# Causal quadratic attention with fused projections and FFN: output matmuls in half rows for two heads, fill in groups of 8

## The diff under test

Half-row outputs for two heads, and whole groups of fill.

A tile's outputs become two halves. In the first half head m (0 or 1) uses rows 0 to 63 of its tile and the other head uses rows 64 to 127, side by side, each into its own bank; in the second half they change places. Every second tile `turn_about` flips m, so that tiles h-1 and h finish their second halves one behind the other with the arrangement that follows. Between first and second halves stand a tile's scores and, where due, a group of fill; the second halves wait on `s_turn`, which the last closing first half raises, since both halves add into the same banks. The last three tiles of a stage keep the full-row form. A fill group is issued whole (8 matmuls of a projection, the 8 transposes, the 4 or 5 of block sums); `drive` allows a group when the fill owed has reached 16 units in an open place, 6 at a changeover and 2 at the start of a pair. `NU` (buffers of squares) goes from 4 to 6, `WRING` (slots for streamed weights) from 7 to 5. The block sums and `step` now have their rows in both row halves. `outputs_ready` collects the waits.

```diff
--- before.py
+++ after.py
@@ -29,14 +29,16 @@
 INV1024 = 1.0 / 1024.0
 INV127 = 1.0 / 127.0
 
-NU = 4
+NU = 6
 LOOK = 3
 NB = 6
-STEP_US = 0.86
+STEP_US = 0.66
+SWITCH_US = 0.2
+BUNCH = 8
 SLOT_US = 0.215
 QRING = 8
 NX1 = 4
-WRING = 7
+WRING = 5
 VB = 130
 VROW = NP * VB
 SUM_DOWN = 2.0 ** -11
...
@@ -106,10 +108,10 @@
         bank["held"][b] = n
         return n, b
 
-    def matmuls(n, total, per=2, unit=None):
-        for i in range(0, total, per):
-            o.add(o.tensor, "fill", n, i, min(i + per, total))
-            yield per if unit is None else unit
+    def matmuls(n, total, cost):
+
+        o.add(o.tensor, "fill", n, 0, total)
+        yield cost
 
     slast = set()
     evac = set()
...
@@ -127,15 +129,13 @@
 
     def proj_v(c, tt, half):
         n, b = begin("V", c, tt, half)
-        yield from matmuls(n, NCH)
+        yield from matmuls(n, NCH, 8)
         o.add(o.vector, "values", c, tt, half)
 
     def block_sums(c):
         for part in range(3):
             n, b = begin("S", c, part)
-            yield from matmuls(n, 4)
-            if c:
-                o.add(o.tensor, "fill", n, 4, 5)
+            yield from matmuls(n, 5 if c else 4, 4)
             o.add(o.vector, "sums", c, part)
 
     ring_order = [(c, w, j) for c in range(2, QC) for w in ("K", "Q") for j in range(NP)]
...
@@ -212,12 +214,39 @@
 
             at(10.0 if c == 0 else 5.5, invert)
 
-        for g in range(first, last + LOOK):
-            if g < last:
-                scores(g)
-            if g - LOOK >= first:
-                outputs(g - LOOK)
-            yield 1
+        def half(g, is_first, closes):
+            o.add(o.tensor, "half", g, turn_about[0], is_first, closes)
+
+        for j in range(first, last + LOOK):
+            h = j - LOOK
+            if h < first:
+                scores(j)
+                yield 1, "open"
+                continue
+            run_until(lambda: h in masked)
+            if j >= last:
+                o.add(o.tensor, "outputs", h)
+                ended(h)
+                yield 1, "start"
+                continue
+            i, n = tiles[h][2], tiles[h][3]
+            if i == 0:
+                scores(j)
+                yield 1, "start"
+                half(h, True, False)
+            else:
+                closes = i % 2 == 1 or i == n - 1 or j == last - 1
+                half(h, True, closes)
+                scores(j)
+                yield 1, "cross" if closes else "open"
+                if closes:
+                    turn_about[0] = 1 - turn_about[0]
+                    if i % 2:
+                        half(h - 1, False, False)
+                    half(h, False, False)
+                    ended(h)
+
+    turn_about[0] = 0
 
     mm2 = set()
     turned = set()
...
@@ -354,12 +383,18 @@
                 yield from post(c - 1, [it])
 
     def drive(main, steps, fill, total):
+
+
         given = 0.0
+        done = 0
         live = True
-        for i, _ in enumerate(main):
+        for n, place in main:
+            done += n
             clock["now"] += STEP_US
             run_later()
-            while live and given < total * (i + 1) / steps:
+            room = {"open": 2 * BUNCH, "cross": BUNCH - 2, "start": 2}[place]
+            bunch = False
+            while live and total * done / steps - given >= room:
                 w = next(fill, None)
                 if w is None:
                     live = False
...
@@ -367,6 +402,9 @@
                     given += 0.01
                     break
                 else:
+                    if not bunch:
+                        clock["now"] += SWITCH_US
+                        bunch = True
                     given += w
                     clock["now"] += SLOT_US * w
                     run_later()
...
@@ -787,24 +830,58 @@
                                       start=True, stop=True, tile_position=(r, 0))
             m.then_inc(s_scores, 1)
 
-        def outputs(g):
+        def outputs_ready(g):
             c, p, i, n, subs, cols, diag = tiles[g]
-            u = ub[g % NU]
             if diag:
                 lane.wait_ge(s_mask, nth["mask", g])
             else:
                 lane.wait_ge(s_square, g + 1)
+            for kt, qo, w, col in subs:
+                lane.wait_ge(s_values, nth["values", kt // 4, kt % 4, p // 4])
             if i == 0:
-                k = c * NP + p
                 lane.wait_ge(s_sums, 3 * (c + 1))
-                for ab in range(2):
-                    if k:
-                        lane.wait_ge(s_spill_b if ab else s_spill_a, k)
-                    base = p * VB + ab * 2
-                    tensor.matmul(oab[:, ab * 512: ab * 512 + 512], bs[c % 2][:, base: base + 128], step,
-                                  start=True, stop=False)
+                if c * NP + p:
+                    lane.wait_ge(s_spill_a, c * NP + p)
+                    lane.wait_ge(s_spill_b, c * NP + p)
+
+        def constants(c, p, m):
+
+            for r, ab in ((0, m), (64, 1 - m)):
+                base = p * VB + ab * 2
+                tensor.matmul(oab[:, ab * 512: ab * 512 + 512], bs[c % 2][r:r + 64, base: base + 128],
+                              step[r:r + 64, :], start=True, stop=False, tile_position=(r, 0))
+
+        def outputs_half(g, m, is_first, closes):
+
+
+            c, p, i, n, subs, cols, diag = tiles[g]
+            u = ub[g % NU]
+            if is_first:
+                outputs_ready(g)
+                if i == 0:
+                    constants(c, p, m)
+            else:
+                lane.wait_ge(s_turn, turned[0])
             for j, (kt, qo, w, col) in enumerate(subs):
-                lane.wait_ge(s_values, nth["values", kt // 4, kt % 4, p // 4])
+                for r, ab in ((0, m), (64, 1 - m)):
+                    base = kt * VROW + p * VB + ab * 2
+                    mm = tensor.matmul(oab[:, ab * 512 + qo: ab * 512 + qo + w], vx[r:r + 64, base: base + 128],
+                                       u[r:r + 64, ab * 512 + col: ab * 512 + col + w], start=False,
+                                       stop=(not is_first and i == n - 1 and j == len(subs) - 1),
+                                       tile_position=(r, 0))
+            if not is_first:
+                mm.then_inc(s_outputs, 1)
+            elif closes:
+                mm.then_inc(s_turn, 1)
+                turned[0] += 1
+
+        def outputs(g):
+            c, p, i, n, subs, cols, diag = tiles[g]
+            u = ub[g % NU]
+            outputs_ready(g)
+            if i == 0:
+                constants(c, p, 0)
+            for j, (kt, qo, w, col) in enumerate(subs):
                 for ab in range(2):
                     base = kt * VROW + p * VB + ab * 2
                     m = tensor.matmul(oab[:, ab * 512 + qo: ab * 512 + qo + w], vx[:, base: base + 128],
...
@@ -941,8 +1024,8 @@
                 lane.wait_ge(s_outputs, outputs_done[(c - 1) * NP - 1])
             vector.tensor_copy(dst[:, lo:hi], bk[:, 0:hi - lo]).then_inc(s_sum_hi, 1)
             lane.wait_ge(s_sum_hi, nth["sums", c, part])
-            vector.tensor_tensor(dst[64:128, lo:hi], bk[64:128, 0:hi - lo], dst[64:128, lo:hi],
-                                 ALU.subtract).then_inc(s_sums, 1)
+            vector.scalar_tensor_tensor(dst[:, lo:hi], dst[:, lo:hi], c_rest, bk[:, 0:hi - lo],
+                                        ALU.mult, ALU.add).then_inc(s_sums, 1)
 
         def mask(g):
             diag = tiles[g][6]
...
@@ -1115,13 +1198,12 @@
     tri2 = np.ascontiguousarray(np.concatenate([tri, tri], axis=1))
     identm = np.eye(128, dtype=np.float16)
     sel = np.zeros((128, 192), np.float16)
-    sel[:, 64] = SUM_DOWN
-    sel[:, 128] = SUM_DOWN
+    sel[:, 64:161:32] = SUM_DOWN
     fold = np.zeros((128, 128), np.float16)
     step = np.zeros((128, 512), np.float16)
-    for r in (0, 64):
-        fold[r:r + 5, 0] = 1.0
-        fold[r:r + 5, 64] = 1.0
+    for r in (0, 32, 64, 96):
+        if r < 64:
+            fold[r:r + 5, 0::32] = 1.0
         step[r, :] = 0.5 / SUM_DOWN
         for i in range(1, 4):
             step[r + i, 128 * i:] = 0.5 / SUM_DOWN
```

More of the change, by code:

```diff
@@ L161, in plan @@
     buf = {}
+    turn_about = [0]
     def attention(c):
@@ L183, in scores, with ended @@
                 masked.add(g)
-        def outputs(g):
+        def ended(g):
             c, p, i, n, subs, cols, diag = tiles[g]
-            run_until(lambda: g in masked)
-            o.add(o.tensor, "outputs", g)
             if i == n - 1:
                 finish(c * NP + p)
+                return True
+            return False
         def finish(k):
@@ L277, in turn @@
         n, b = begin("T", t)
-        yield from matmuls(n, NCH, 4, 1)
+        yield from matmuls(n, NCH, 2)
         turned.add(t)
@@ L476, in build_nc @@
     c_eps = consts[:, 1:2]
+    c_rest = consts[:, 2:3]
     def st(i):
@@ L495, in build_nc @@
     s_filled, s_scores, s_outputs = sem("filled"), sem("scores"), sem("outputs")
```

(9 more changed lines are left out.)

## What the kernel has to compute

```python
# per core: x is 2048 x 1024, 16 heads of 64
q = proj(Wq) * d ** (-0.5); k = proj(Wk); v = proj(Wv)
s = einsum('bhqd,bhkd->bhqk', q, k)
attn = where(causal, 1.0 + s + 0.5 * s * s, 0.0)
o = einsum('bhqk,bhkd->bhqd', attn, v)
o = o / (sum(attn, -1) + EPS)
x = layernorm(x + o.transpose(0, 2, 1, 3).reshape(b, t, dim) @ Wo.T)
# int8 row quantization, integer matmul with weight_q, scales, bias
x = layernorm(x + quantized_matmul(x, weight_q, weight_scale) + bias)
```

## Baseline

| | |
|---|---|
| time, median of 3 | 691.82 us (687.77 to 698.49) |
| profiled execution | 690.04 us, span of its slowest core 688.5 us |
| TensorE matmul busy | 575.2 us, 84% |
| VectorE busy | 339.4 us, 49% |
| ScalarE busy | 368.1 us, 53% |
| GpSimd busy | 76.0 us, 11% |
| L848 squares, 288 | 301.6 us |
| L810 output matmuls, 640 | 170.6 us |
| L784 score matmuls, 640 | 110.7 us |
| mean granted TensorE clock of that core | 0.948 |

### Its profile

The page is one execution under the profiler, slowest core; times in us unless marked ns, Lnnn a source line. Parts: engine busy times, 40 slices in busy tenths (PEclk is TensorE's granted clock), DMA queues, the critical chain, the costliest instruction groups (busy, mean ns, idle before and its releaser), DMA issues.

```text
span 688.5 us, 9679 instructions; the slowest of 8 cores (678.7 to 688.5 us)
## 1 busy us (share of the span) xinstructions
PE 575.2 (84%) x2809; PEld 213.5 (31%) x2809; DVE 339.4 (49%) x755; ACT 368.1 (53%) x417; POOL 76.0 (11%) x124
## 2 busy tenths in 40 slices
PE   1988998962998997989999989899888998975573
PEld 0333443420333332323333333333222232232231
DVE  0234456621587665424766544432453254375865
ACT  0000443330555664446777767679888898932221
POOL 9000012232122111122000000010000000000000
PEclk9999999995899999999999999999998999998777
DMA  8996356656328223565312020241000000016003
GB/s 147 168 151 103 46 88 116 100 133 137 61 73 167 54 87 99 86 163 121 60 27 47 24 85 25 85 155 31 15 18 17 24 23 25 24 69 199 1 0 123
DMA packets 31075, 54.69 MB, mean 79 GB/s; under 512 B 9136, under 2 KB 9136, under 8 KB 31024
## 3 DMA queue, kind: packets, MB, share of 16 engines
q0 software_dynamic: 14976, 31.46, 25.5%
q1 hardware_dynamic: 16048, 22.61, 11.1%
HBM read 61.13 MB, written 8.52 MB: 101 GB/s over the span
## 4 chain that ended last, share of the span: by engine, by line
PE 55%; DMA 17%; DVE 8%; issue 8%; ACT 6%; SPq 2%; POOL 2%; DVEq 0%; ACTq 0%; POOLq 0%
PE oab L810 16%; PE ps L784 10%; PE fb L695 10%; PE fb L743 6%; PE fb L767 6%; DMA wv_sb<-wv 5%; DMA zscr<-rz 5%; PE fb L707 4%; ACT u L848 4%; DMA rzb<-zscr 3%; DMA zg<-osb 2%; DMA zg<-x 2%; PE oab L804 2%; ACT osb L854 1%; DVE fb L1045 1%
## 5 line engine op out<-in xcount | busy, mean ns | idle before, releaser
L848 ACT ACTIVATE u<-ps,consts 128x1024 f16<-128x1024 f32 (+1 forms) x288 | 301.6, 1066 | 170.7 <-PE ps L784 166.8
L810 PE MATMUL oab<-u,vx 128*128 128x512 f16 (+3 forms) x640 | 170.6, 357 | 2.1 <-DVE u L952 2.0
L784 PE MATMUL ps<-qT,kT 64*128 64x512 f16 (+3 forms) x640 | 110.7, 359 | 3.9 <-ACT u L848 3.9
L743 PE MATMUL fb<-wo_sb,slot 128*128 128x512 f16 x256 | 72.3, 402 | 27.4 <-POOL slot L651 11.9
L952 DVE SCALAR_TENSOR_TENSOR u<-u,cst_sb 128x256 f16<-128x256 f16 (+1 forms) x96 | 50.3, 527 | 85.1 <-ACT u L848 84.5
L767 PE MATMUL fb<-wf_sb,xqT 128*128 128x512 f16 x256 | 69.5, 402 | 8.1 <-DMA wf_sb<-wf 2.3
L695 PE MATMUL fb<-slot,wr 128*128 128x512 f16 x256 | 70.5, 392 | 5.0 <-DVE bs L944 2.5
L707 PE MATMUL fb<-wv_sb,slot 128*128 128x512 f16 x256 | 64.2, 383 | 6.1 <-DMA wv_sb<-wv 3.3
L784 PEld LDWEIGHTS ps<-qT,kT 64*128 64x128 f16 x640 | 28.5, 93 | 125.8 <-issue 125.2
L810 PEld LDWEIGHTS oab<-u,vx 128*128 128x128 f16 x640 | 40.0, 98 | 63.6 <-issue 52.1
L860 ACT ACTIVATE junk<-x 128x1024 int8<-128x1024 f32 x32 | 33.7, 1055 | 34.4 <-DVE x L983 18.9
(11 more groups left out here) (70 smaller groups left out, 455.4 us busy)
## 6 DMA issues: line engine op xcount, KB each, us to landing
rzb<-zscr SPq DMA_DIRECT2D x64, 128.0 KB, 3.0
x<-x_tok POOLq DMA_DIRECT2D x16, 512.0 KB, 5.7
out<-x SPq DMA_DIRECT2D x16, 512.0 KB, 3.2
slot<-xT POOLq DMA_DIRECT2D x16, 256.0 KB, 9.9
wr<-wk POOLq DMA_DIRECT2D x16, 256.0 KB, 5.4
wr<-wq POOLq DMA_DIRECT2D x16, 256.0 KB, 4.2
osb<-osb SPq DMA_DIRECT2D x28, 128.0 KB, 2.3
wk_sb<-wk POOLq DMA_DIRECT2D x8, 256.0 KB, 18.4
```

The costliest lines, as they stand in the source:

```text
L743: m = tensor.matmul(bk[:, :], slot[O_SLOT[c]][:, p * 512 + tt * 128: p * 512 + (tt + 1) * 128], wo[:, (half * NCH + p) * 512:(half * NCH + ...
L784: m = tensor.matmul(pt[:, ab * 512 + col: ab * 512 + col + w], kT[r:r + 64, p * T + kt * 128: p * T + (kt + 1) * 128], qT[r:r + 64, at + q ...
L810: m = tensor.matmul(oab[:, ab * 512 + qo: ab * 512 + qo + w], vx[:, base: base + 128], u[:, ab * 512 + col: ab * 512 + col + w], start=Fal ...
L848: scalar.activation(dst, src, AF.Square, bias=c_rs, scale=RSQRT2).then_inc(s_square, 1)
```

## On the chip

The kernel now needs 0.59% more time.

| | before | changed kernel |
|---|---|---|
| median | 692.71 us | 697.01 us |
| lowest | 687.77 us | 692.80 us |
| profiled execution, span of the slowest core | 688.5 us | 691.3 us |

The ratio is 1.0059, with a 95% interval of 1.0030 to 1.0088: the changed kernel is slower by about 4 us, clear of the noise but well under 2%. The forecast was 675 us.

The account below looks back on a forecast made before the run. Where the change acts, TensorE and ScalarE were taken to share the limit. Credits of 4, 5 and 8 us in stages 1, 2 and 3, 17 us in all, took 691.8 us to 675 us, range 656 to 696 us.

Parts of the forecast that it names:

- That a step spends 0.22 us in two turns between 64-row and 128-row matmuls: TensorE's tile step: 0.86 us in all, its matmuls need 0.64 us, so about 0.22 us goes into two turns.
- That TensorE alone would save 38 us, 22 of them in stage 3 and 12 in stage 2: Turns removed less turns added at fill groups: 26 less 4 us in stage 3, 19 less 7 in stage 2; 38 net.
- That the wait between the halves is mostly covered: Between a tile's output halves: the scores and fill set between them mostly cover the wait.
- That stage 3 gains 8 us out of the 13.9 us that ScalarE waited there for scores: Stage 3: 8 us credited, out of the 13.9 us that squares waited for scores there.
- That groups of 8 starve ScalarE by about 0.8 us each: At most fill groups: next scores stay away about 2.7 us against at most 1.9 us of squares, ScalarE idles about 0.8.
- That stages 1 and 2 gain 4 and 5 us: Stages 1 and 2: credited with 4 and 5 us, as not all of TensorE's saving lies on the path.
- That stage 0 comes out even: Stage 0: turns removed and turns added at fill groups were taken to come out even, with no gain credited.
- The strongest way to the other side: Stages 2 and 3: starved ScalarE 44 us, changeovers 10 us, 54 against 38 saved, giving 708 us; slower had chance 0.14.

## Review

### Why the prediction was wrong

**The measured outcome.** The kernel became about 4 us slower (ratio 1.0059, 1.0030 to 1.0088), where 675 us, 17 us faster, had been forecast. The main cause has two parts. In stage 3 the time saved on TensorE was hidden behind ScalarE's squares: 149.8 us before, 150.1 after, where 8 us had been credited. Stage 0, which was to come out even, grew from 68.0 to 74.9 us, because whole groups of fill make TensorE wait there, 9.5 instead of 3.2 us. Stages 1 and 2 gave only 1.8 and 3.8 us. With stage 0 alone put back to its old form the changed kernel took 687.41 us, 0.9948 of the kernel before (0.9907 to 0.9988).

**That a step spends 0.22 us in two turns between 64-row and 128-row matmuls: right.** In the changed kernel pairs of half-row matmuls, scores and outputs mixed, start 0.21 to 0.22 us apart, where a scores pair had been followed by full-row outputs only after 0.32 us. The Trainium skill, "TensorEngine Tiling (Array Packing)", section Key Properties, says that a change of the tiling mode, unlike one between tiles of a mode, drains TensorE; the 0.32 against 0.22 us agrees.

**That TensorE alone would save 38 us, 22 of them in stage 3 and 12 in stage 2: too large by about half.** With squares made half as wide in both forms, so that ScalarE is out of the way and TensorE is busy over 113 of 120 us, the changed form was ahead by 11.0 us in stage 3 and 5.1 in stage 2. The turns themselves came out nearly as forecast, 20 us net in stage 3. What was left out are small waits of the new order, about 7 of the missing 11 us there: 2.9 us between the halves, 2.9 us before pairs of scores, 1.3 us for queries. About 2 us stay open.

**That the wait between the halves is mostly covered: nearly right.** Where only a tile's full scores stand between them, about half of the changeovers show 0.32 instead of 0.22 us, 36 of 60 on each core in stages 2 and 3, about 3.5 us in all.

**That stage 3 gains 8 us out of the 13.9 us that ScalarE waited there for scores: wrong, and the largest missed term.** The wait did not shrink: 18.2 us after, each on its kernel's slowest core. TensorE's wait for squares grew in its place, from 3.3 to 14.4 us between 460 and 600 us; between groups of fill two tiles take 2.01 us, about the time of two squares, while TensorE alone does two tiles in 1.41 us. Of ScalarE's 15.1 us of idle in stage 3 before, 9.4 us stood at the changes between head pairs, where a spill of the output banks and the first outputs of the next pair have to go by before more scores are issued; faster matmul pairs leave that in place, and it was 11.2 us after. Only 5.7 us were elsewhere, so the 8 us credited could not have been had there at all without a shorter pair change. That ScalarE holds the stage is shown by making squares half as wide in both forms: stage 3 then took 129.3 us in the changed form and 140.3 in the old one, 11.0 us apart, against 0.3 us with whole squares. The Trainium skill, "TensorEngine Tiling (Array Packing)", section PSUM Bottleneck, says that tiling makes TensorE faster but not the emptying of PSUM; these runs agree, as the squares are what empties the score banks.

**That groups of 8 starve ScalarE by about 0.8 us each: the effect is there, but it is not what decides.** Single waits behind a group reach 1.49 us. With the fill of stage 3 in fours the longest wait was 0.8 us, but there were 31 of them and the stage took 151.7 us; with fill in twos it took 150.5. The idle time nearly kept its sum (18.9 us with groups of 8, 19.3 and 17.7 with fours and twos) and only changed its shape. Why the sum comes out so nearly alike in all forms is not settled by these runs; the part at pair changes, 9.2 to 11.2 us, is common to all.

**That stages 1 and 2 gain 4 and 5 us: right in direction, too high.** They gained 1.8 and 3.8 us, and the 1.8 is not clear of the spread between cores. Here the groups were needed: half rows with fill in twos took 157.9 and 155.1 us, not less than the 154.7 and 155.0 before. Its matmuls turn between 64 and 128 rows 114 and 178 times in these stages, as often as in the kernel before (112 and 176), and those of the changed kernel 68 and 70 times.

**That stage 0 comes out even: wrong, and it set the sign.** It took 74.9 instead of 68.0 us. The term priced only TensorE's turns and put the waits that whole groups bring at nothing. Fill in twos brings stage 0 of the changed kernel back to 68.9 us, so the groups lengthen it. TensorE's waits in the stage grew by 6.3 us (mean over the cores), and two of them make up nearly all of it. The first is at the start: no group is due yet behind the first scores, and TensorE stands 2.53 us on every core until ScalarE has loaded its table (1.28 us) and done a square; in the kernel before, and with fill in twos, fill stands there and this wait does not exist. The second is behind VectorE, 3.6 us: VectorE stands for denominators still on their way by DMA, 8.8 us in the mean instead of 0.6, and its copies that free the fill banks come after that in its order. On core 2, whose stage 0 is the longest, it was 12.4 us, and one copy held TensorE for 5.61 us. The transfers themselves had not become slower: SyncE's gathers of the denominators took 3.3 us to landing there, against 3.5 in the kernel before. Behind the pause of 5.61 us the clock was granted at 0.54 for 11 us, which is the lower of its two levels, 1.2 GHz, for most of it, and eight fill matmuls took 3.57 instead of 1.90 us; behind the pause at the start, eight took 3.38 us on the same core. Over the eight cores the mean granted clock in stage 0 fell from 0.994 to 0.964. The Trainium skill, "TensorE: Matmul & The Clock Gate", section What's actually happening, has an idle TensorE at half rate, 1.2 GHz, and a busy one at 2.4 GHz; the trace agrees.

With the reciprocal planned later TensorE's wait for those copies was gone (0.1 us), but the 2.53 us at the start stayed, stage 0 came down only to 72.1 us, and stage 1 rose by 3.4 us; on core 2 TensorE waited there 19.0 instead of 12.9 us for normalized outputs, which came later. So the chain of small transfers behind the denominators (gather, reciprocal, spread) is not shortened by moving its place in VectorE's order. Whether fewer weight loads beside that chain would shorten it, and whether fill in twos at the start of stage 0 alone would give the 2.53 us back, was not tried.

**The strongest way to the other side** named in the forecast, 708 us by starved squares and changeovers, did not come about either; ScalarE idled only 3.8 us more in stage 3 (15.1 to 18.9 us), and the loss was in stage 0, which it had not named.

### What to carry to other kernels

Before a saving on one engine is credited to a stage, split the other engine's idle time there by where it stands: idle at a change between units of work, where banks have to be emptied, is not bought back by faster steps between the changes. When work is regrouped, check the in-order engines that empty the banks: here a reciprocal that waited for a DMA in front of a bank copy held TensorE for 5.61 us at one place. Look at the first step of the pipeline too: a rule that saves fill up for a group leaves nothing to do while the first square is awaited, 2.53 us here. Cutting the suspected engine's work in both forms, and comparing the two, tells in one pair of runs whether the saving is there and hidden, and how large it is: 11.0 us here, half of what the count of turns had promised.

### What the runs showed of the hardware

The half-row pairs of scores and outputs followed each other at 0.21 to 0.22 us even when the stationary operands and the heads changed with each pair; a start at the other number of rows came at 0.31 to 0.32 us. A pause of TensorE of 5.61 us in stage 0 was followed by 11 us at a granted clock of 0.54, although TensorE was 9.34 us busy in them, so part of the price of the pause came after it. Small transfers took long for their size, before the change as after it: SyncE's gathers of 2 KB had a median of 3.3 us from issue to landing in the changed kernel and 3.5 us before, and VectorE once stood 6.88 us for one. ScalarE's load of its function table took 1.28 us in front of the first square.
